# Placing expert rows: one-hot rows built for eight tiles at a time, with the names multiplied in on GpSimd

## The diff under test

The tiles are taken in chunks of eight (CH = 8), with two buffers of a chunk each. For each chunk VectorE compares all eight block rows in one instruction (`is_hi`), then all eight `in_lo` rows in one, without the name. GpSimd multiplies `is_hi` by the names into `in_hi`. TensorE waits once a chunk, for VectorE's `in_lo` and GpSimd's `in_hi`, makes eight products and hands the chunk back. The table that results is the same.

```diff
@@ -1305,10 +1305,12 @@
                 slot, hi, lo, name = (sb2(n, [P, K, TILES]) for n in ("slot", "hi", "lo", "name"))
                 has = sb2("has", [P, TILES])
                 slot_i, part_i = (c2.enter_context(nc.sbuf_tensor(f"{n}_{blocks}", [P, K, TILES], I32)) for n in ("slot_i", "part_i"))
-                in_lo, in_hi = sb2("in_lo", [P, 4, P]), sb2("in_hi", [P, 4, blocks])
+                CH = 8
+                NCH = K * TILES // CH
+                in_lo, is_hi, in_hi = sb2("in_lo", [P, 2, CH, P]), sb2("is_hi", [P, 2, CH, blocks]), sb2("in_hi", [P, 2, CH, blocks])
                 tab, none, spare = (sb2(n, [P, blocks]) for n in ("tab", "none", "spare"))
                 a_done, b_done = sig("a_done", 1), sig("b_done", 1)
-                hot_ready, hot_used = sig("hot_ready", K * TILES), sig("hot_used", K * TILES)
+                lo_ready, hi_ready, named, hot_used = (sig(n, NCH) for n in ("lo_ready", "hot_ready", "named", "hot_used"))
                 block = c2.enter_context(nc.Block())
 
                 @block.sync
@@ -1325,10 +1327,24 @@
                         ins = pe.matmul(B[2 + h][:, 0:HT_ * E], const("ones"), ah, start=True, stop=True)
                     ins.then_inc(b_done.sem, 1)
 
-                    for n in range(K * TILES):
-                        pe.wait_ge(*hot_ready(n + 1))
-                        ins = pe.matmul(B[4][:, 0:blocks], in_lo[:, n % 4, :], in_hi[:, n % 4, :],
-                                        start=(n == 0), stop=(n == K * TILES - 1)).then_inc(hot_used.sem, 1)
+                    for c in range(NCH):
+                        pe.wait_ge(*lo_ready(c + 1))
+                        pe.wait_ge(*named(c + 1))
+                        for n in range(CH):
+                            ins = pe.matmul(B[4][:, 0:blocks], in_lo[:, c % 2, n, :], in_hi[:, c % 2, n, :],
+                                            start=(c == 0 and n == 0), stop=(c == NCH - 1 and n == CH - 1))
+                        ins.then_inc(hot_used.sem, 1)
+
+                @block.gpsimd
+                def _(pool):
+                    names_ = name[:].rearrange("p k t -> p (k t)")
+                    for c in range(NCH):
+                        pool.wait_ge(*hi_ready(c + 1))
+                        if c >= 2:
+                            pool.wait_ge(*hot_used(c - 1))
+                        pool.tensor_tensor(in_hi[:, c % 2], is_hi[:, c % 2],
+                                           names_[:, c * CH:(c + 1) * CH].unsqueeze(2).to_broadcast([P, CH, blocks]), ALU.mult)\
+                            .then_inc(named.sem, 1)
 
                 @block.vector
                 def _(dve):
@@ -1386,15 +1402,19 @@
                     st_.link(dve.scalar_tensor_tensor(out=lo[:], in0=hi[:], scalar=-float(P), in1=slot[:],
                                                       op0=ALU.mult, op1=ALU.add))
 
-                    for n in range(K * TILES):
-                        k, t = n // TILES, n % TILES
-                        if n >= 4:
-                            dve.wait_ge(*hot_used(n - 3))
-                        dve.tensor_scalar(in_lo[:, n % 4, :], const("block_no"), lo[:, k, t:t + 1], name[:, k, t:t + 1],
-                                          ALU.is_equal, ALU.mult)
-                        dve.tensor_scalar(in_hi[:, n % 4, :], const("block_no")[:, 0:blocks], hi[:, k, t:t + 1], None, ALU.is_equal)\
-                            .then_inc(hot_ready.sem, 1)
-                    dve.wait_ge(*hot_used(K * TILES))
+                    los, his = (v_[:].rearrange("p k t -> p (k t)") for v_ in (lo, hi))
+                    numbers = const("block_no")
+                    for c in range(NCH):
+                        cs = slice(c * CH, (c + 1) * CH)
+                        if c >= 2:
+                            dve.wait_ge(*named(c - 1))
+                        dve.tensor_tensor(is_hi[:, c % 2], numbers[:, 0:blocks].unsqueeze(1).to_broadcast([P, CH, blocks]),
+                                          his[:, cs].unsqueeze(2).to_broadcast([P, CH, blocks]), ALU.is_equal).then_inc(hi_ready.sem, 1)
+                        if c >= 2:
+                            dve.wait_ge(*hot_used(c - 1))
+                        dve.tensor_tensor(in_lo[:, c % 2], numbers.unsqueeze(1).to_broadcast([P, CH, P]),
+                                          los[:, cs].unsqueeze(2).to_broadcast([P, CH, P]), ALU.is_equal).then_inc(lo_ready.sem, 1)
+                    dve.wait_ge(*hot_used(NCH))
 
                     st_.link(dve.tensor_copy(tab[:], B[4][:, 0:blocks]))
                     st_.link(dve.tensor_scalar(none[:], tab[:], 0.0, None, ALU.is_equal))
```

More of the change, by code:

```diff
@@ L71 @@
            "up_psum", "gelu_ready", "down_psum", "copied", "logits", "stage_ready",
-           "c_turned", "c_ready", "x_turned", "xT_ready", "u_psum", "u_ready", "uT_psum", "h_ready", "yb_psum", "yb_ready", "scan_ready", "a_done", "b_done", "c_done", "d_done", "e_done", "hot_ready", "hot_used"]
+           "c_turned", "c_ready", "x_turned", "xT_ready", "u_psum", "u_ready", "uT_psum", "h_ready", "yb_psum", "yb_ready", "scan_ready", "a_done", "b_done", "c_done", "d_done", "e_done", "hot_ready", "lo_ready", "named", "hot_used"]
 class Signal:
```

## The program it belongs to

```python
logits = xf @ Wr
probs = jax.nn.softmax(logits, axis=-1)
scores, experts = jax.lax.top_k(probs, TOP_K)
...
h = jax.nn.gelu(xf[idx] @ W1[e] + b1[e], approximate=False)
y_e = h @ W2[e] + b2[e]
y = y.at[idx].add(y_e * (w_e[idx] * valid)[:, None])
```

## The kernel as it stood

| what | value |
|---|---|
| time, median of 3 | 3262.56 us (3259.05 to 3270.6) |
| profiled execution | 3262.1 us, span 3260.3 us |
| granted clock, mean | 0.881 |
| PE busy | 2602.5 us (80%) |
| DVE busy | 2164.6 us (66%) |
| ACT busy | 1826.0 us (56%) |
| POOL busy | 1748.1 us (54%) |

### Its profile

The page is one execution under the profiler, slowest core; times in us unless marked ns, Lnnn a source line. Parts: engine busy times, 40 slices in busy tenths (PEclk is TensorE's granted clock), DMA queues, the critical chain, the costliest instruction groups (busy, mean ns, idle before and its releaser), DMA issues. The chain is left out here.

```text
span 3260.3 us, 103632 instructions
## 1 busy us (share of the span) xinstructions
PE 2602.5 (80%) x30256; PEld 2064.2 (63%) x30257; DVE 2164.6 (66%) x7900; ACT 1826.0 (56%) x5826; POOL 1748.1 (54%) x1918
## 2 busy tenths in 40 slices
PE   4984588759999979987999993479849999979571
PEld 2753477637777768955777761367727777748561
DVE  5767711178888857736888887552169999978525
ACT  3551034359999923346999985114338888846220
POOL 1532067537777727024777772037627777747271
PEclk9995599979999969988999996569979999999675
DMA  2000344421111130001333320125434555500132
GB/s 98 3 2 26 125 141 145 116 69 39 39 39 39 29 131 0 0 1 47 79 77 77 77 58 1 46 90 150 123 92 117 116 116 116 116 4 3 48 101 68
DMA packets 195606, 225.39 MB, mean 69 GB/s; under 512 B 24707, under 2 KB 166019, under 8 KB 194404
## 3 DMA queue, kind: packets, MB, share of 16 engines
q1 hardware_dynamic: 182788, 197.56, 22.7%
q0 software_dynamic: 12672, 25.98, 3.0%
HBM read 201.68 MB, written 21.76 MB: 69 GB/s over the span
## 5 line engine op out<-in xcount | busy, mean ns | idle before, releaser
L1730 POOL TENSOR_TENSOR sx<-sx,rs 128x1028 f32<-128x1028 f32 x384 | 731.8, 1906 | 297.3 <-DVE rs L1870 297.2
L1815 ACT ACTIVATE sx<-sx,nm 128x257 f32<-128x257 f32 x1536 | 770.6, 505 | 125.5 <-DVE nm L1858 115.3
L1858 DVE CUSTOM_DVE_ANT_0 sx<-bank,rows 128x257 f32<-128x257 f32 x1024 | 392.7, 422 | 62.6 <-PE bank L1805 46.7
L1534 ACT ACTIVATE hT<-bank,B 128x128 f32<-128x128 f32 x714 | 206.0, 368 | 324.9 <-PE bank L1502 322.8
L348 POOL TENSOR_TENSOR rstd<-var,nhalf 128x8 f32<-128x8 f32 x48 | 78.9, 1644 | 426.4 <-DVE var L379 426.4
L1815 ACT ACTIVATION_READ_ACCUMULATOR sx<-sx,nm 128x1 f32 x1536 | 290.0, 189 | 0.0
L1805 PE MATMUL bank<-kT,qb 32*128 32x257 f32 x3072 | 275.4, 428 | 3.5 <-DVE nm L1858 3.5
L1794 PE MATMUL bank<-pt,vs 128*32 128x128 f32 x6144 | 245.6, 276 | 19.9 <-ACT pt L1824 6.2
L1875 DVE COPY pt<-bank 128x512 f32<-128x512 f32 x384 | 253.6, 660 | 1.9 <-PE bank L1749 1.7
L1749 PE MATMUL bank<-C,sx 128*128 128x128 f32 x1536 | 251.8, 286 | 3.0 <-POOL sx L1730 2.8
L1560 DVE TENSOR_TENSOR yb<-bank,b2s 128x128 f32<-128x128 f32 x159 | 46.3, 291 | 309.8 <-PE bank L1515 306.8
(11 more groups left out here) (378 smaller groups left out, 5788.9 us busy)
## 6 DMA issues: line engine op xcount, KB each, us to landing
ct<-in_ctxT SPq DMA_DIRECT2D x384, 128.5 KB
W<-in_L_w SPq DMA_DIRECT2D x159, 256.0 KB
rows<-rows_x SPq DMA_DIRECT2D x256, 128.5 KB
keep<-rows_keep SPq DMA_DIRECT2D x128, 128.5 KB
yg<-copy_outs SPq DMA_DIRECT2D x40, 256.0 KB
token_rows<-XN SPq DMA_DIRECT2D x24, 256.0 KB, 2.3
W<-in_L_w SPq DMA_DIRECT2D x1, 6144.0 KB, 16.9
W<-in_L_w SPq DMA_DIRECT2D x39, 128.0 KB
```

What stands on the lines that cost most here:

```text
L1730: pool.tensor_tensor(sx[:, j, :, 0:KEYS], sx[:, j, :, 0:KEYS], rs[:, j, :].unsqueeze(2).to_broadcast([P, 4, KEYS]), ALU.mult).then_inc(p_r ...
L1815: ins = act.activation(sx[:, j, h, 0:KEYS], sx[:, j, h, 0:KEYS], ACT.Exp, bias=nm[:, j, h:h + 1], scale=-1.0, accum_out=sm[:, j, h:h + 1])
L1858: dve.tensor_tensor_reduce(sx[:, j, h, 0:KEYS], B[h][:, 0:KEYS], add, -1.0, 3.0e38, ALU.add, ALU.min, nm[:, j, h:h + 1]).then_inc(s_summed ...
```

## Timing with the edit

Change in run time: +0.34%.

The changed kernel took 3271.97 us, median of 42 runs (3262.88 to 3285.42); the kernel before took 3260.96 us, also in 42 (3251.74 to 3270.6). The ratio is 1.0034, 95% interval 1.0027 to 1.0041: 11 us slower, with 8.8 to 13.4 as the interval. The profiled execution took 3281.07 us, more than most runs of the changed kernel, so it is read for its stages and not for its total.

A forecast was written before the change was run, and what follows sets the result against it. The prediction took TensorE's own pace at 1.2 GHz to bound the placing loops. Later first products added 4.4 us, less 0.5 to 1 saved, about +3.5 us; it forecast 3265.5 us, within 3254 to 3275.

The forecast's parts named there:

- TensorE paces the loops: Three placing loops: TensorE's own pace at 1.2 GHz, 3.47 us for eight products, so the loops keep their length.
- the equal pitch at 39 and 87 columns: Placing loops before the change: TensorE busy 0.434 us a tile at both widths, taken as its own pace.
- The saving of up to 0.5 us in each loop that VectorE also paced: Placing loops: at most 0.5 us less each where VectorE also set the pace; 0.5 to 1 us in the sum.
- The strongest way to a faster kernel: Placing loops: unbroken products raise TensorE to 2.4 GHz, saving 10, 10 and 6 us, 3236 us; faster by over 0.3%: 0.10.
- the longer start of each loop: Start of the three placing loops: first product later by about 1.8, 1.5 and 1.1 us, 4.4 in all.
- the lead: Before each loop's first product: wait for is_hi then GpSimd, 0.9 + 1.3 us and a handover, or for in_lo.
- even one after another: Inside the loops: all other work for eight tiles, about 3.4 us in sequence, fits into TensorE's 3.47 us.
- The likeliest case: Whole kernel: 3265.5 us, about 3.5 us or 0.1% slower; chance 0.80 of staying within 0.3%.
- the case that had been given 0.10: Whole kernel: slower by over 0.3%, chance 0.10.

## Afterwards

### Why the prediction was right on the cause and short on the size

**TensorE paces the loops, so less VectorE work buys nothing: right, on thin evidence.** TensorE's stretch in the first loop was 27.8 us before and 27.6 us after, though VectorE's one-hot instructions fell from 128 to 16. The forecast had argued from the equal pitch at 39 and 87 columns, 0.434 us a tile. That did not settle it: VectorE's own pitch before was 0.430 us a tile, and its in_hi took 236 ns for 39 columns and 252 for 87. So the trace before could not tell which of the two would hold the other back. The changed kernel shows it: there VectorE waits and TensorE keeps 0.431 us. In the other loops the stretch did not move by more than 0.03 us. The saving of up to 0.5 us in each loop that VectorE also paced came to 0.2 us in the first and nothing in the second, 0.3 us in all where 0.5 to 1 was forecast.

**The granted clock would not rise: right.** The strongest way to a faster kernel was that unbroken runs of products lift TensorE's clock from 1.2 to 2.4 GHz. In the changed kernel it stayed at 0.50 in all three loops, with TensorE busy 27.6 of 31.2 us in the first. The gain of that case, 10 us in each long loop, was too large as well: while the buffers were still free, GpSimd's first two products started 3.08 us apart (361.13 and 364.21), since the two engines took turns. At that pace of eight tiles, and not at 2 us, a long loop would have saved an estimated 3 us.

**The main cause of the slowdown is the longer start of each loop: right in kind, too small in size.** The forecast had 1.8, 1.5 and 1.1 us, 4.4 in all. The traces show 2.8, 2.5 and 1.8 us, 7.0 in all, and loops that are 6.8 us longer. This is the larger part of the 11 us. With the old loop put back and only its start delayed by the same amounts, the kernel was 0.31% slower (0.19 to 0.43), against 0.34% (0.27 to 0.41) for the change. With chunks of four, the first product came 1.89 us after the first one-hot instruction, not 3.37, and the loops were 3.3 us shorter.

**The term that was mis-sized** is the lead, the time until the first product can start: "is_hi and then GpSimd, 0.9 + 1.3 us", or in_lo, whichever came last. Both durations were good: is_hi took 0.88 us, and GpSimd's product 1.35 us in a run in which VectorE made in_lo of the first chunk ahead and then stood idle. From is_hi to the first product that run has 2.44 us, 1.87 more than the 0.57 of the kernel before, which is the 1.8 forecast. But in the changed kernel VectorE starts in_lo at the moment at which GpSimd could start, and the two took turns. The product took 2.26 us beside in_lo, and the next is_hi, 0.88 us alone, took 2.03 us beside the product. So the lead is a sum and not the longer of two branches: 0.80 us until in_lo begins, 1.22 us of in_lo, 1.20 us more of GpSimd's product and 0.15 us to TensorE, 3.37 in all. GpSimd's product was longer by 0.91 us in each of the three loops (2.26 against 1.35, 2.06 against 1.15, 1.62 against 0.71), 2.7 us together, which accounts for the step from the 4.4 forecast to the 7.0 measured. The forecast had noted that the work fits TensorE's pace "even one after another", and used this for the pace but not for the start.

The Trainium skill, "GPSIMD Engine Reference", section "Specifications", says that GpSimd shares its SBUF interfaces with VectorE and contends with instructions there that have two SBUF inputs. All of these VectorE comparisons have two, and the traces agree, with the 0.91 us by which in_lo lengthens the product. The Trainium skill, "GPSIMD Engine Reference", section "Elementwise — side-by-side cycle accounting", gives about 2.6 cycles an element for a two-input product, by which 696 elements at the page's 1.2 GHz would take an estimated 1.51 us; the 1.35 us measured alone decides. The Trainium skill, "VectorE: DVE Perf Modes", section "The TRN2 errata", gives (N + 151) / 0.96 ns for an fp32 tensor_tensor, by which 1024 and 696 elements take an estimated 1224 and 882 ns; the trace has 1222 and about 880.

**The rest of the difference.** The medians differ by 11.0 us (8.8 to 13.4), and the loops account for 6.8. About 4 us are lost elsewhere. That goes with the granted clock: its mean over an execution had a median of 0.879 in the runs of the change, and of 0.881 in 23 runs of the kernel before made beside the experiments. With two levels, 0.50 and 1.00, the time at the lower one is 2 x (1 - clock) x span, on average 793 us against 777. The loops, all at the lower level, give 6.8 of those 16 us. In the 23 runs each us more at the lower level went with 0.29 us of time, so the other 9 would give some 3 us. This is a correlation and not a test. It is not a cost of GpSimd in the loop: with the names multiplied in by VectorE the kernel was 16 us slower than before (10 to 21), and its loops only 6.0 us longer. Nor did it visibly grow with a delay: in the old kernel with its loops started late, 6.9 us in the loops went with 10 us of time (6.2 to 14.0), and twice that delay, 13.8 us in the loops, with 16 us (10 to 21). Two traces of the unchanged kernel differ by 9.4 us in the stretch between the first two loops. Which stage loses the 4 us, and why the clock is a little lower there, stays open.

**The chances.** The likeliest case was put at 3265.5 us, 2.9 us above the 3262.56 of the first three runs (its own sum was 3.5), or 0.1% slower, with 0.80 for less than 0.3% either way. The time came out at 3272.0 us, inside the range of 3254 to 3275, but at 0.34% just past that bound, in the case that had been given 0.10. The range held it by its width and not by the sum: the sum was 3.5 us and the change 11. Had the lead been counted as a sum, 7 us in the loops alone would have stood at 0.2%, and a spread of some microseconds between executions would have called for a larger chance on the slower side.

### What to carry to other kernels

Find out first which engine paces a loop. An equal pitch at two widths is no proof while the other engine's instructions hardly depend on the width either; look for the engine that never waits. Where both run at the same pitch, as here (0.430 and 0.434 us), at most the small difference can be gained by relieving one of them. Batching the work of an engine that is not the pace gained nothing inside the loop here, and the wait for the first whole batch was added at the start of every loop that stands alone on the path. When GpSimd and VectorE instructions with two inputs from SBUF fall into the same few microseconds, add their durations in the start-up of a chain, and look for the same instruction with two durations.

### What the runs showed of the hardware

- VectorE comparisons with two SBUF inputs and GpSimd's tensor_tensor took turns: GpSimd 1.35 us alone and 2.26 us beside a 1.22 us comparison, VectorE 0.88 us alone and 2.03 us beside GpSimd. The cost to GpSimd was 0.91 us at 696, 576 and 312 elements alike. The one that began first kept its own length: in_lo was 1.21 to 1.23 us whether GpSimd worked or not.
- A 128x128 by 128xN fp32 product with weights of its own took TensorE 0.431, 0.431 and 0.433 us at a granted clock of 0.50 for N = 87, 72 and 39 (27.58, 27.56 and 13.85 us for 64, 64 and 32 products).
- The stages between the loops are far less repeatable than the loops: 1738.00 and 1728.63 us for the same stretch of one kernel, against 28.68 and 28.68 us for its first loop.
